# A gated four-layer kernel on eight cores: last two norms joined, norms inside neighbouring blocks, later weights loaded later, idle products moved and added

**Trace summary.** How to read it: one execution, slowest core, us unless ns; L and a number is a source line. 1 busy time by engine, 2 the same in 40 slices (tenths; PEclk the granted TensorE clock), 3 DMA queues, 4 the chain that set the end, 5 groups by cost and what they waited for, 6 DMA issues and landing times. The chain is left out here.

```text
span 486.7 us, 12457 instructions; the slowest of 8 cores (479.2 to 486.7 us)
## 1 busy us (share of the span) xinstructions
PE 442.6 (91%) x4640; PEld 309.1 (64%) x4640; DVE 301.0 (62%) x701; ACT 292.6 (60%) x646; POOL 206.8 (42%) x367
## 2 busy tenths in 40 slices
PE   8897889999999999999999999988799789957984
PEld 3466456867786777767776867775357556743661
DVE  1771679578857875786689578851363537254843
ACT  2635257878786877777786868784333354635531
POOL 1010288768858794978578657840000000000000
PEclk9959999999999999999999999999899896798998
DMA  6898000421041114122212000000000000000000
GB/s 155 273 284 272 3 0 22 136 60 54 23 154 45 52 34 142 45 60 82 85 47 70 23 3 1 27 20 2 0 1 3 1 0 1 3 0 2 1 3 11
DMA packets 9227, 26.77 MB, mean 55 GB/s; under 512 B 1872, under 2 KB 5712, under 8 KB 8272
## 3 DMA queue, kind: packets, MB, share of 16 engines
q1 hardware_dynamic: 8592, 25.02, 16.9%
q10 hardware_dynamic: 576, 0.96, 0.8%
HBM read 22.69 MB, written 0.13 MB: 47 GB/s over the span
## 5 line engine op out<-in xcount | busy, mean ns | idle before, releaser
L1510 POOL TENSOR_TENSOR scratch<-scratch,l_rs 128x512 f32<-128x512 f32 x48 | 49.9, 1040 | 38.2 <-DVE l_rs L1554 38.2
L1487 POOL TENSOR_TENSOR scratch<-scratch 128x512 f32<-128x512 f32 x48 | 61.0, 1270 | 1.6 <-DVE scratch L1528 1.6
L1261 PE MATMUL banks<-l_wa,l_y 128*128 128x512 f32 x96 | 52.4, 627 | 3.8 <-ACT scratch L1408 1.3
L754 POOL TENSOR_SCALAR x<-x,gbo 128x256 f32<-128x256 f32 x2 | 1.8, 924 | 118.0 <-DVE gbo L797 118.0
L1505 POOL TENSOR_TENSOR scratch<-scratch,l_rn 128x512 f32<-128x512 f32 x48 | 50.0, 1042 | 3.8 <-POOL l_rn L1499 0.2
L148 PE MATMUL banks<-warm 128*128 128x512 bf16 x160 | 46.3, 415 | 3.2 <-PEq L333 1.3
L762 DVE TENSOR_REDUCE x_mrow<-banks 128x2 f32<-128x512 f32 x64 | 40.7, 686 | 13.2 <-PE banks L632 12.9
L743 ACT ACTIVATE scratch<-banks 128x512 f32<-128x512 f32 x48 | 24.8, 605 | 29.9 <-PE banks L650 16.8
L1549 DVE TENSOR_REDUCE l_ps<-scratch 128x4 f32<-128x512 f32 x48 | 32.8, 684 | 15.3 <-ACT scratch L1434 14.5
L1536 DVE TENSOR_REDUCE l_sums<-scratch 128x8 f32<-128x512 f32 x48 | 32.9, 685 | 12.4 <-ACT scratch L1408 12.0
L1525 DVE TENSOR_TENSOR scratch<-banks,l_tab 128x512 f32<-128x512 f32 x48 | 33.0, 688 | 9.3 <-PE banks L1261 7.5
(11 more groups left out here) (215 smaller groups left out, 984.5 us busy)
## 6 DMA issues: line engine op xcount, KB each, us to landing
l_wa<-in_wa SPq DMA_DIRECT2D x6, 1536.0 KB, 7.8
l_wf<-in_wf SPq DMA_DIRECT2D x6, 580.5 KB, 4.3
l_wa<-in_wa SPq DMA_DIRECT2D x6, 512.0 KB, 4.0
w<-in_w SPq DMA_DIRECT2D x1, 2752.0 KB, 13.5
l_vm<-scratch SPq DMA_DIRECT2D x24, 96.0 KB, 2.1
l_qkscale<-in_qkscale SPq DMA_DIRECT2D x1, 768.0 KB, 16.9
l_vm<-scratch SPq DMA_DIRECT2D x24, 32.0 KB, 2.2
cf<-in_cf ACTq DMA_DIRECT2D x1, 448.0 KB, 10.0
```

Source lines behind the costliest of these rows:

```text
L1261: pe.matmul(qk_bank, t.y[:, tile * P:(tile + 1) * P], weights(d)[:, n * BANK:(n + 1) * BANK], start=True, stop=True).then_inc(projected, 1)
L1487: pool.tensor_tensor(qk, ta, tb, ALU.add).then_inc(rotated, 1)
L1510: pool.tensor_tensor(p, p, t.rs[:, N % 2, :].unsqueeze(2).broadcast_to([P, 4, P]), ALU.mult).then_inc(p_normed, 1)
```

**Timings so far.**

- time, median of 3 runs: 485.67 us (483.09 to 493.9)
- profiled execution: 488.49 us; span of the slowest core (core 5) 486.7 us
- spans of the eight cores: 479.2 to 486.7 us
- busy on core 5: TensorE 91%, VectorE 62%, ScalarE 60%, GpSimd 42%
- first cross, core 5, granted clock: 1.00 to 26 us, 0.50 from 27 to 36 us, 1.00 from 37 to 47 us, 0.50 from 48 to 50 us
- first cross, DMA: 258 to 400 GB/s from 26 to 46 us, none from 48 us on
- third cross, core 5, granted clock: 0.50 from 406 to 418 us, 1.00 from 420 us on
- third cross, mean clock 400 to 430 us, cores 0 to 7: 0.99, 0.94, 0.77, 1.00, 1.00, 0.77, 1.00, 1.00

**Reference program.**

```python
def _layernorm(x, axis=-1, eps=1e-05):
    m = jnp.mean(x, axis=axis, keepdims=True)
    v = jnp.var(x, axis=axis, keepdims=True)
    return (x - m) / jnp.sqrt(v + eps)
...
    x = x + jnp.tanh(g_xattn[3]) * _L3_xattn_ref(_layernorm(x, axis=-1), ctx_1024, ctx_1024, L3_xattn_wq, L3_xattn_bq, L3_xattn_wk, L3_xattn_bk, L3_xattn_wv, L3_xattn_bv, L3_xattn_wo, L3_xattn_bo)
    x = x + jnp.tanh(g_ffn[3]) * _L3_ffn_ref(_layernorm(x, axis=-1), L3_ffn_weight, L3_ffn_ln_gamma, L3_ffn_ln_beta)
    return x
```

**Patch.**

- A norm is a class whose parts are emitted at the head of the block of the cross attention, or of the quantised part, that follows it: four crosses and the last feed-forward part.
- The last two norms are one: its rstd is taken from variance x 1.001 + 1e-8.
- Of `w`, only the six matrices of layer 1's cross come in the first cross (384 KB); the other 2368 KB are issued by SyncE in the local transformer. So are the weights of its second slot (2628 KB), at its start.
- Idle products: W2 stands behind the first scores instead of ahead of them, W3 behind the fifth, and their numbers per layer grow from 0, 2, 2, 2 to 3, 3, 4, 4 and from 0, 1, 1, 1 to 3, 2, 3, 3.

```diff
-W_KEYS, W_FIRST = 4 * P, 10 * P
+W_KEYS, W_FIRST, W_NEXT = 4 * P, 10 * P, 16 * P
...
-    for n, v in (("eps5", 1e-5), ("eps3", 1e-3), ("lnoff", 10 * np.log(2.0))):
+    for n, v in (("eps5", 1e-5), ("eps3", 1e-3 * 1e-5), ("lnoff", 10 * np.log(2.0))):
...
-    sp.dma_start(g.w[:, W_FIRST:], a["w"][:, W_FIRST:]).then_inc(g.rest_loaded, 16)
+    sp.dma_start(g.w[:, W_FIRST:W_NEXT], a["w"][:, W_FIRST:W_NEXT]).then_inc(g.rest_loaded, 16)
...
-    for d in range(WEIGHT_SLOTS):
-        for part in ("qkv", "wo", "ffn"):
-            load_part(g, t, d, part, sp)
+    for part in ("qkv", "wo", "ffn"):
+        load_part(g, t, 0, part, sp)
+
+
+def load_later(g, sp):
+
+    sp.dma_start(g.w[:, W_NEXT:], g.a["w"][:, W_NEXT:]).then_inc(g.later_loaded, 16)
...
+class Norm:
...
+    def done(self, eng):
+
+        eng.wait_ge(self.normed, 2 * self.use + 2)
+
+    def tensor(self, pe):
+        g = self.g
+        pe.matmul(self.cen, g.f("center"), self.src, start=True, stop=True).then_inc(self.centered, 1)
+        for side in self.sides:
+            side.tensor(pe)
+        keep_warm(g, pe, self.warm[0])
+        pe.wait_ge(self.squared, self.use + 1)
+        pe.matmul(self.var, g.f("mean"), self.sq[:, :], start=True, stop=True).then_inc(self.variance, 1)
+        keep_warm(g, pe, self.warm[1])
...
+    def scalar(self, act):
...
+        act.wait_ge(self.centered, self.use + 1)
+        act.activation(self.sq[:, :], self.cen, ACT.Square).then_inc(self.squared, 1)
+
+        act.wait_ge(self.variance, self.use + 1)
+        act.activation(self.rs[:, :], self.var, ACT.Ln, scale=self.grow, bias=self.g.f(self.eps, 1)).then_inc(self.rstd, 1)
+        act.wait_ge(self.rstd, 2 * self.use + 1)
+        act.activation(self.rs[:, :], self.rs[:, :], ACT.Exp, scale=-0.5).then_inc(self.rstd, 1)
...
-CROSS_ORDER = ("W0 R0:0 R1:1 R2:2 R3:3 W4 R4:4 R5:5 | W1 R6:0 T0 R7:1 R8:2 W2 S0:3 S1:4 S2:5 S3:0 R9:1 | T1 R10:2 R11:3 W3 R12:1 | "
-               "S4:4 S5:5 S6:2 S7:0 R13:3 | T2 R14:1 R15:4 | U0 U1 U2 U3 S8:3 S9:5 S10:2 S11:1 T3 V0 V1 V2 V3 U4 "
+CROSS_ORDER = ("W0 R0:0 R1:1 R2:2 R3:3 W4 R4:4 R5:5 | W1 R6:0 T0 R7:1 R8:2 S0:3 W2 S1:4 S2:5 S3:0 R9:1 | T1 R10:2 R11:3 | R12:1 | "
+               "S4:4 W3 S5:5 S6:2 S7:0 R13:3 | T2 R14:1 R15:4 | U0 U1 U2 U3 S8:3 S9:5 S10:2 S11:1 T3 V0 V1 V2 V3 U4 "
...
-WARM_TIMES = {0: (3, 2, 2, 2), 1: (7, 4, 1, 1), 2: (0, 2, 2, 2), 3: (0, 1, 1, 1), 4: (0, 2, 7, 6)}
+WARM_TIMES = {0: (3, 2, 2, 2), 1: (7, 4, 1, 1), 2: (3, 3, 4, 4), 3: (3, 2, 3, 3), 4: (0, 2, 7, 6)}
...
-def cross_attention(g, l, tmp):
+def cross_attention(g, l, norm, tmp):
...
+            norm.tensor(pe)
+            norm.done(pe)
             for s in before:
                 s.tensor(pe)
...
-                    "W": lambda n: keep_warm(g, pe, WARM_TIMES[n][l], TURN_BANK if n in (0, 1, 4) else VALUES_BANK)}
+                    "W": lambda n: keep_warm(g, pe, WARM_TIMES[n][l], TURN_BANK)}
...
             def reload_qkv(u, given):
                 reload("qkv", u, v_filled, GROUPS * (u + 1))
+                if u == TILES:
+                    load_later(g, sp)
...
+            for d in range(1, WEIGHT_SLOTS):
+                for part in ("qkv", "wo", "ffn"):
+                    load_part(g, t, d, part, sp)
             run((gather, reload_qkv, reload_wo, reload_ffn))
...
-            norm(g.x[:, :], to_y, sides=[], warm=(3, 7) if l else (3, 10), load_tables=l == 0)
-            phase(cross_attention, g, l)
+            phase(with_norm, cross_attention, g, l, warm=(3, 7) if l else (3, 10), load_tables=l == 0)
...
-                norm(g.x[:, :], to_y, sides=[weights], warm=(2, 4))
-                norm(g.y[:, :], to_y, "eps3", scale=g.vec("gamma"), shift=g.vec("beta"), warm=(3, 4))
-                phase(quantised_ffn, g, weights)
+                phase(with_norm, quantised_ffn, g, weights, eps="eps3", scale=g.vec("gamma"), shift=g.vec("beta"),
+                      sides=[weights], warm=(1, 4), grow=1.0 + 1e-3)
```

More of the change, by code:

```diff
@@ L322, in sync, with __init__, vector @@
         pass
[L325 to L333, removed]
+class Norm:
+    def __init__(self, g, use, src, outs, eps, tmp, scale=None, shift=None, sides=(), warm=(0, 0), load_tables=False, grow=1.0):
+        self.g, self.use, self.src, self.outs, self.eps, self.scale, self.shift, self.sides = g, use, src, outs, eps, scale, shift, sides
+        self.warm, self.load_tables, self.grow = warm, load_tables, grow
+        self.centered, self.squared, self.variance, self.rstd, self.normed = (
+            g.sem(f"ln_{n}") for n in ("centered", "squared", "variance", "rstd", "normed"))
+        self.sq, self.rs = tmp("ln_sq", [P, SEQ], F32), tmp("ln_rs", [P, SEQ], F32)
+        self.cen, self.var = g.ps[:, 0, 0:SEQ], g.ps[:, 1, 0:SEQ]
+    def done(self, eng):
[9 more added lines that the diff above has]
+        keep_warm(g, pe, self.warm[1])
+    def sync(self, sp):
+        for side in self.sides:
+            side.sync(sp)
+    def scalar(self, act):
+        if self.load_tables:
+            act.preload_act_table_set(EXP_AND_LN)
+        act.wait_ge(self.centered, self.use + 1)
[4 more added lines that the diff above has]
+        act.activation(self.rs[:, :], self.rs[:, :], ACT.Exp, scale=-0.5).then_inc(self.rstd, 1)
+    def vector(self, dve):
+        for side in self.sides:
+            side.vector(dve)
+        dve.wait_ge(self.rstd, 2 * self.use + 2)
+        for rows, out in self.outs:
+            ins = dve.tensor_tensor(out, self.cen[rows], self.rs[rows, :], ALU.mult)
+        if self.scale is None:
+            ins.then_inc(self.normed, 2)
+            return
+        ins.then_inc(self.normed, 1)
+        dve.wait_ge(self.normed, 2 * self.use + 1)
+        dve.tensor_scalar(self.outs[0][1], self.outs[0][1], self.scale, self.shift, ALU.mult, ALU.add).then_inc(self.normed, 1)
@@ L334, in _, with layernorm @@
+def layernorm(g, use, src, outs, eps, tmp, **kw):
+    norm = Norm(g, use, src, outs, eps, tmp, **kw)
+    with g.nc.Block() as block:
         @block.tensor
         def _(pe):
[L336 to L341, removed]
@@ L342, in _ @@
-            keep_warm(g, pe, warm[1])
+            norm.tensor(pe)
         @block.sync
         def _(sp):
-            for side in sides:
-                side.sync(sp)
+            norm.sync(sp)
         @block.scalar
         def _(act):
[L351 to L357, removed]
@@ L358, in _ @@
-            act.wait_ge(rstd, 2 * use + 1)
-            act.activation(rs[:, :], rs[:, :], ACT.Exp, scale=-0.5).then_inc(rstd, 1)
+            norm.scalar(act)
         @block.vector
         def _(dve):
[L363 to L371, removed]
+            norm.vector(dve)
@@ L386, in tensor @@
         pe.wait_ge(g.rest_loaded, REST_LOADS)
+        if l > 1:
+            pe.wait_ge(g.later_loaded, 16)
         for p in range(2):
@@ L989, in sync, with quantised_ffn @@
         pass
-def quantised_ffn(g, weights, tmp):
+def quantised_ffn(g, weights, norm, tmp):
     nc = g.nc
@@ L1005, in _ @@
         def _(dve):
+            norm.vector(dve)
+            norm.done(dve)
             chain = Chain(dve, own)
@@ L1022, in _ @@
                                      op0=ALU.mult, op1=ALU.add).then_inc(updated, 1)
+        @block.scalar
+        def _(act):
+            norm.scalar(act)
         @block.tensor
         def _(pe):
-            keep_warm(g, pe, 2)
+            norm.tensor(pe)
+            norm.done(pe)
             for i, side in enumerate((high, low)):
@@ L1617, in gated_layers @@
         g.part_loaded = {part: [g.sem(f"{part}_loaded{i}") for i in range(WEIGHT_SLOTS)] for part in ("qkv", "wo", "ffn")}
+        g.later_loaded = g.sem("later_loaded")
         g.gates_prepared, stored = g.sem("gates_prepared"), g.sem("stored")
@@ L1630, in norm, with with_norm @@
             norms[0] += 1
+        def with_norm(work, *args, eps="eps5", tmp, **kw):
+            at = Norm(g, norms[0], g.x[:, :], to_y, eps, tmp, **kw)
+            norms[0] += 1
+            work(*args, at, tmp=tmp)
         everywhere = slice(0, P)
@@ L1662, in _ @@
                 sp.wait_ge(g.rest_loaded, REST_LOADS)
+                sp.wait_ge(g.later_loaded, 16)
 def lay_out(inputs):
```

**Predicted.** TensorE was taken to pace the crosses, with VectorE waiting, and the tail to be one chain without slack. 485.7 - 4.8 (norms, borders) - 4.0 (loads) + 1 (local stage) - 3 (products, clock), rounded to 476 us; 8 in 10 between 471.5 and 481.

**After the run.** Run time went up by 3.3%.

The changed kernel takes 501.34 us where the kernel before takes 485.73 us: ratio 1.033, 95% interval 1.027 to 1.039. It is slower, and outside the range of the prediction. The profiled execution took 499.73 us, with spans from 480.9 to 497.9 us; before they lay between 479.2 and 486.7 us. Times are medians over all runs of a kernel, and the ratios leave out the runs in which one die is slower at a lower granted clock, such as the 514.8 us among the four runs of the kernel with products put back and loads early, whose median is 481.9 us without it.

A forecast was written before the change was run, and what follows sets the result against it.

The forecast's parts named there:

- Step "+4 us" for the products: Crosses: 16 more idle products of 0.24 us, W2's no longer filling a wait, cost +4 us if TensorE is the limit throughout.
- -6 + 4 - 1.5: Crosses: held clock -6 us, added idle products +4, 1.5 us of them absorbed by waits; entered in the sum as -3.
- Step "a held clock saves 6 us": First and third cross: more idle products hold full clock on most cores, saving some 3 us and 3 to 4; taken as -6.
- Step "joined norms and fewer block borders, -4.8 us": Tail and block borders: one norm less saves 3.6 us, five borders at 0.25 us each save 1.2 us; together -4.8 us.
- Step "loads, -4 us": First cross: later weight loads remove TensorE's 2.6 us standstill, read as late code, and the 1.4 us half clock after: -4.0 us.
- 1.4 us for the half clock behind the standstill: First cross: the clock at half soon after TensorE's standstill costs 1.4 us, which goes when the loads come later.
- The extra 1 us feared in the local transformer: Start of the local stage: some of the gain from later loads may come back there, +1 us.
- the products' step: Crosses: added and moved idle products, with the held clock and absorption by waits counted in, give -3 us.

**Why the prediction was wrong.**

**The main cause: where the idle products stand.** The change moved them from ahead of each group of four scores, where TensorE waits anyway, to between the first and the second score, and added sixteen. With them put back, and all else of the change kept, the kernel took 479.5 us instead of 501.3; moved and increased alone, in the kernel before, they took it from 485.7 to 504.2 us. The place decides: with the new numbers but in the old places (and none in the first cross, which has six in the change) the kernel took 477.3 us; with the new places but the old numbers 489.6 us, 10.0 us above the kernel with the products put back. The number costs only in the new places, where the added products, six of them in the first cross, make the other 11.8 us. The products' bank moved with their place and was not tested by itself; their own duration is the same in both banks (0.60 us for two, 1.04 us for four).

**How the place costs.** Ahead of the scores, TensorE waits for VectorE's sum anyway: the scores began 1.45 us after the turning of maxima (TensorE's transpose of the row maxima, once for each group of four scores) with two products in that wait and with none, and 1.77 us with four. Between the scores every product is on the path, and it parts matmuls that otherwise overlap. Each score uses 32 of the 128 rows. Sixteen matmuls of four scores take 1.63 us together; torn, the four of the first take 1.10 us and the twelve of the rest 1.15 us. With two products it was 1.30 us more from the start of the scores to the next turning, 0.54 for the products and 0.76 for the tearing. With the new numbers behind all four scores the distance was still 4.41 us against 4.74, because there the products part the scores from the next row. The Trainium skill, TensorE: Matmul & The Clock Gate, in its Part 3 on packing small matmuls, says that matmuls on different groups of 32 rows run at the same time in the array. The trace agrees (1.63 us for sixteen on four groups of rows against 1.10 us for four on one). It also shows the overlap end at a product on all rows: the next score began only 0.06 us before the last of two products had ended.

**Step "+4 us" for the products.** The prediction counted 16 products of 0.24 us and saw that they leave a wait, but not that they tear a group, and it let waits absorb 1.5 us of them. At full clock the two distances between turnings grew by 3.0 us in the first cross (4.69 + 4.34 against 3.18 + 2.90), 2.4 us in the second and 3.2 us in the fourth: 8.5 us in three crosses, where 4 was forecast for all four. These three hold twelve of the sixteen products, 2.9 us at 0.24 us each, so the growth is more than the products themselves. Its own terms, -6 + 4 - 1.5, give -3.5 and not the -3 it used.

**Step "a held clock saves 6 us".** This is the one that failed outright, in its sign. The forecast took more products to mean a held clock on most cores in the first and the third cross. In the first cross three of eight cores held it throughout, against two before. In the fourth cross every core held 2.4 GHz between the turnings before; after, five of eight fell to 1.2 GHz, and on core 5 the second distance took 7.16 us instead of 2.89, where a core that held its clock took 4.34. That cross alone is 9.5 us longer on the slowest core. In the third cross the first distance was 5.9 to 6.1 us on all eight cores, against 2.69 on the six that held their clock before. With the old numbers in the new places seven cores fell in the fourth cross; with more products in the old places, none. So the fall there goes with products between the scores, not with too few of them; with the products behind all four scores no core fell in the fourth cross, but all eight did in the third. An estimate of the shares: the slowest core spent 61 us at half clock, and 43 with the products put back; if each of the 18 us more cost half a microsecond, the clock took 9 of the 18.8 us between their spans (497.9 and 479.1 us) and the longer path the rest. What in that pattern drops the clock was not isolated: in the first cross cores 5 and 7 ran the same instructions at nearly the same times, and only core 5 fell.

**Step "joined norms and fewer block borders, -4.8 us": right.** From the first norm at the tail to the last write of x it is 11.2 us before and 7.1 after (-4.1), where one norm less was put at 3.6. A border is worth the 0.25 us that was said, seen in the fourth cross: 8.44 us from squaring to first turning before, 8.19 with the norm inside the block (products in the old places), at full clock.

**Step "loads, -4 us": the standstill went as forecast, its worth in time is open.** TensorE's standstill in the first cross, 2.1 us or more on seven of eight cores and 0.3 on the eighth, was gone with the loads moved. It came back on all eight (2.0 us on core 5) when, with the products put back, the loads were moved back too; that kernel took 482.5 us against 479.5 with late loads, but each is 0.987 times the kernel before, so the 2.6 us that the standstill was put at are seen in the trace and not in the time. The other part of the term, 1.4 us for the half clock behind the standstill: before, six cores fell to half clock at some time between 42.6 and 47.1 us; with late loads none did, but with the products put back and the loads early again none did either, so this gain is not shown to be the loads'. The extra 1 us feared in the local transformer did not come: 290.3 us against 290.7. That the standstill is late code was only argued. What speaks for it is that its place goes by the count of instructions: behind 97 of 128 matmuls in the kernel before and with the loads moved back, and behind 91 with six products more ahead of them. With these products and the loads early, four cores stood still for 0.5 to 1.2 us, two for 0.1 to 0.2 and two not at all. The Trainium skill, Runtime: NRT & Kernel Launch, section Instruction fetch mechanics, says that an engine's sequencer fetches its next block of instructions by a DMA queue of its own; no run here shows the fetch itself.

The sum of norms and loads was close, though what each of the two brings in time was not separated: 485.7 - 4.8 - 4.0 + 1 = 478, and the kernel without the new products measured 479.5 us. The miss is the products' step, forecast at -3 and measured at +21.8.

**What to carry to other kernels.**

Put idle matmuls only into a wait that the timeline shows, and look at what ends the wait; a place after it is on the path. Keep full-height instructions from between matmuls that use different rows at once: here one such tear cost 0.76 us. Judge idle products by a distance that repeats (here turning to turning) on a core that holds its clock, and by how many cores lose it.

**What was not expected of the hardware.**

More matmuls can go with less clock: with the old numbers of products, moving them alone took the cores at half clock in the fourth cross from none to seven of eight. With sixteen products more and in the new places, the slowest core spent about 61 us at half clock, against 40 before (mean granted clock 0.939 of 497.9 us and 0.959 of 486.7 us). And while loads filled the DMA queues (281 to 364 GB/s on core 5), TensorE stood still for 2.1 to 3.6 us on seven cores and 0.3 on the eighth, at a matmul without a wait in a stretch that needs none of those loads; with the loads moved later no core did.
